# A graph-attention layer on 8 cores: an earlier flag, maxima, ratio and table load, and a core's own rows of x taken from its node order

**Trace summary.** One profiled execution on the slowest core, in us unless ns is written; L12 is line 12 of the kernel. 1 busy time (PEld: TensorE's weight loads), 2 busy tenths in 40 slices (PEclk: granted clock), 3 DMA queues, 4 the chain that ended last, 5 costly groups with the idle time before them and its releaser, 6 DMA issues.

```text
span 50.9 us, 833 instructions; the slowest of 8 cores (49.0 to 50.9 us)
## 1 busy us (share of the span) xinstructions
PE 25.5 (50%) x285; PEld 21.4 (42%) x285; DVE 32.2 (63%) x71; ACT 28.9 (57%) x44; POOL 34.2 (67%) x52
## 2 busy tenths in 40 slices
PE   0360000498593006999679999970898940000000
PEld 0230000304592007999479999960775620000000
DVE  0000396998999910199799969925999849990000
ACT  0570440855799807999994498099994060580000
POOL 3999999999979999999999944973000028600000
PEclk9999999999999999999999999999999999655555
DMA  0299599999899999999998989841000000003000
GB/s 0 49 299 301 84 259 287 325 309 357 274 316 322 335 309 348 361 367 335 316 335 283 332 274 320 320 185 51 0 0 0 0 0 6 0 6 103 13 0 0
DMA packets 2391, 9.90 MB, mean 194 GB/s; under 512 B 273, under 2 KB 530, under 8 KB 1746
## 3 DMA queue, kind: packets, MB, share of 16 engines
q1 hardware_dynamic: 2304, 9.70, 60.8%
q10 hardware_dynamic: 82, 0.13, 1.2%
HBM read 9.70 MB, written 0.13 MB: 193 GB/s over the span
## 4 chain that ended last, share of the span: by engine, by line
DMA 50%; SPq 13%; DVE 8%; ACT 7%; issue 5%; PE 4%; POOL 2%; ACTq 0%; DVEq 0%
DMA adj<-adj_t 50%; SPq L271 11%; ACT word L385 6%; PE acc L319 3%; SPq L269 2%; DVE adj L463 1%; PE acc L322 1%; DVE res L549 1%; POOL total L256 1%; DVE mean_var L535 1%; DVE z L526 1%; DVE z_stats L531 1%; DVE both L516 1%; POOL eps_den L688 1%; ACT below L434 1%
## 5 line engine op out<-in xcount | busy, mean ns | idle before, releaser
L463 DVE SCALAR_TENSOR_TENSOR adj<-early,nd,word 128x512 f32<-128x512 f32 x32 | 22.0, 744 | 6.1 <-ACT word L385 6.0
L319 PE MATMUL acc<-g,adj 128*128 128x130 f16 x128 | 17.5, 233 | 6.6 <-POOL g L632 4.6
L385 ACT ACTIVATE word<-adj 128x1024 uint8<-128x1024 int32 (+2 forms) x12 | 15.9, 1340 | 6.1 <-DMA adj<-adj_t 6.1
L322 PE MATMUL acc<-g,adj 128*128 128x130 f16 x128 | 17.4, 232 | 0.0
L319 PEld LDWEIGHTS acc<-g,adj 128*128 128x128 fp8e4 x128 | 13.2, 105 | 8.2 <-DVE adj L463 4.4
L322 PEld LDWEIGHTS acc<-g,adj 128*128 128x128 fp8e4 x128 | 13.4, 104 | 0.0
L632 POOL TENSOR_TENSOR g<-g 128x520 f16<-128x520 f32 x8 | 8.9, 1139 | 1.4 <-ACT g L390 1.4
L663 POOL TENSOR_TENSOR g<-xs,g 128x512 f32<-128x512 f32 x8 | 8.3, 1060 | 0.1
L251 POOL MEMSET word<- 128x2048 f32 x4 | 7.0, 1794 | 0.0
L475 DVE TENSOR_TENSOR x_a<-xs,acc 128x512 f32<-128x512 f32 x4 | 2.6, 683 | 6.4 <-DMA xs<-x_all 6.4
L256 POOL TENSOR_TENSOR total<-both 128x65 f32<-128x65 f32 x3 | 0.9, 295 | 6.7 <-DVE both L516 6.7
(11 more groups left out here) (62 smaller groups left out, 25.3 us busy)
## 6 DMA issues: line engine op xcount, KB each, us to landing
adj<-adj_t SPq DMA_DIRECT2D x5, 1024.0 KB, 19.4
adj<-adj_t SPq DMA_DIRECT2D x5, 512.0 KB, 10.8
xs<-x_all SPq DMA_DIRECT2D x2, 512.0 KB, 6.4
adj<-adj_t SPq DMA_DIRECT2D x2, 256.0 KB, 25.8
own_t<-x_own_t ACTq DMA_DIRECT2D x1, 128.0 KB, 8.3
own<-x_own SPq DMA_DIRECT2D x1, 128.0 KB, 25.3
out<-res SPq DMA_DIRECT2D x1, 128.0 KB, 1.7
a_row<-a ACTq DMA_DIRECT2D x1, 0.5 KB
```

The costliest lines, as they stand in the source:

```text
L319: nc.tensor.matmul(acc[:, t, 0:2 * W], lanes[:, b, ABOVE_LANE, rows], g[:, 0, b, :, :].rearrange("p h w -> p (h w)"), start=(b == 0), stop ...
L322: return nc.tensor.matmul(acc[:, t, 2 * W:4 * W], lanes[:, b, BELOW_LANE, rows], g[:, 1, b, :, :].rearrange("p h w -> p (h w)"), start=Fal ...
L385: nc.scalar.activation(edge[:, chunk_blocks(c), :], adj[:, chunk_blocks(c), :], ACT.Sign)\
L463: nc.vector.scalar_tensor_tensor(out=code[:, b, :], in0=p_srep, scalar=nd[:, b:b + 1], in1=word[:, b, :], op0=ALU.is_gt, op1=ALU.add).then ...
```

**Timings so far.**

| | before |
|---|---|
| median of 3 runs | 53.84 us (53.74 to 54.71) |
| profiled execution | 53.68 us |
| span of the slowest core in the profile | 50.9 us (all cores: 49.0 to 50.9) |
| busy time of PE / DVE / ACT / POOL | 25.5 / 32.2 / 28.9 / 34.2 us |
| DMA | 9.90 MB, 2391 packets |
| granted TensorE clock, mean | 0.93 |

**Computes.**

```python
# x: (4096, 64) f32, adj: (4096, 4096) int32, a: (128, 1) f32
src, dst = x @ a[:64, 0], x @ a[64:, 0]
e = src[:, None] + dst[None, :]
e = where(e > 0, e, 0.01 * e)                 # leaky relu
e = where(adj > 0, e, -9e15)
h = softmax(e, axis=1) @ x
y = x + h
out = (y - mean(y)) / sqrt(var(y) + 1e-5)     # over the 64 columns
```

**Change tried.** The order of nodes now differs from core to core: the core's own 512 rows are blocks 0 to 3, and the others follow. So `own` is `xs[:, 0:4]`, and it is not loaded; `own_t` is not loaded either, but made by four transposes on TensorE and a copy on ScalarE. The checks are summed after block 29 and the flag is made before the row steps; SyncE reads it before the store. VectorE handles the maxima before its first code, and TensorE forms the sums for `s` before it spreads the maxima. `ratio` is made right after the exponentials and ahead of chunk 2, and the table for the square root is loaded ahead of chunk 6.

```diff
-ACT_ORDER = [("edges", 3), ("high", (0, 0)), ("high", (0, 1)), ("edges", 4), ("s", 0), ("high", (1, 0)), ("high", (1, 1)),
-             ("edges", 5), ("high", (2, 0)), ("high", (2, 1)), ("edges", 6), ("edges", 7), ("high", (3, 0)), ("high", (3, 1)),
-             ("edges", 8), ("ratio", 0), ("edges", 9), ("edges", 10), ("edges", 11)]
+ACT_ORDER = [("ratio", 0), ("edges", 2), ("high", (0, 0)), ("high", (0, 1)), ("edges", 3), ("s", 0), ("edges", 4),
+             ("high", (1, 0)), ("high", (1, 1)), ("edges", 5), ("high", (2, 0)), ("high", (2, 1)), ("root", 0), ("edges", 6),
+             ("high", (3, 0)), ("high", (3, 1)), ("edges", 7), ("edges", 8), ("edges", 9), ("edges", 10), ("edges", 11)]
+CHECKS_AT = 29
-AT = {0: "top turned", 1: "top spread", 14: "s copied"}
+AT = {0: "top spread"}
@@ sync
-            sp.dma_start(own[:, :, :], x_own).then_inc(own_loaded, 16)
-
+
+            sp.wait_ge(flag_ready, 1)
+            is_general = sp.value_load(flag[0:1, 0:1], min_val=0, max_val=1)
             sp.wait_ge(res_by_act, RES_BY_ACT)
             sp.wait_ge(res_by_dve, T - RES_BY_ACT)
             sp.dma_start(out, res[:, :, :]).then_inc(res_stored, 16)
             sp.wait_ge(res_stored, 16)
-            with general(sp):
+            with sp.If(is_general > 0):
@@ tensor
-            pe.wait_ge(own_t_loaded, 16)
+            pe.wait_ge(x_loaded[0], 16)
+            for t in range(T):
+                last = nc.tensor.transpose(p_own_t[:, t * P:(t + 1) * P], xs[:, t, :], ident[:, :])
+            last.then_inc(own_turned, 1)
+            pe.wait_ge(own_t_ready, 1)
             pe.wait_ge(a_ready, 1)
             nc.tensor.matmul(p_srep, a1_rep[:, :], own_t[:, :], start=True, stop=True).then_inc(srep_summed, 1)
...
             nc.tensor.matmul(p_top, ones[0:1, :], log_row[:, :], start=True, stop=False, skip_group_check=True)
-            pe.wait_ge(top_step, 2)
-            nc.tensor.matmul(p_top, ones[0:2, :], top_row[:, :], start=False, stop=True, skip_group_check=True)\
-                .then_inc(top_spread, 1)
             for t in range(T):
                 last = nc.tensor.matmul(p_s[:, t:t + 1], own_t[:, t * P:(t + 1) * P], a1_rep[:, 0:1],
                                         start=True, stop=True)
             last.then_inc(s_summed, 1)
+            pe.wait_ge(top_step, 2)
+            nc.tensor.matmul(p_top, ones[0:2, :], top_row[:, :], start=False, stop=True, skip_group_check=True)\
+                .then_inc(top_spread, 1)
...
+                if b == CHECKS_AT:
+                    pe.wait_ge(checked, 4)
+                    nc.tensor.matmul(p_checks, ones[:, 0:1], checks[:, :], start=True, stop=True).then_inc(checks_summed, 1)
...
-            pe.wait_ge(checked, 4)
-            nc.tensor.matmul(p_checks, ones[:, 0:1], checks[:, :], start=True, stop=True).then_inc(checks_summed, 1)
-
             with general(pe):
@@ scalar
-            act.dma_start(own_t[:, :], x_own_t).then_inc(own_t_loaded, 16)
+            act.wait_ge(own_turned, 1)
+            nc.scalar.copy(own_t[:, :], p_own_t).then_inc(own_t_ready, 1)
             squares(0)
             squares(1)
             edges(0)
             edges(1)
-            edges(2)
...
                 nc.scalar.mul(ratio[:, :], f[:, :], BELOW_BYTE / ABOVE_BYTE).then_inc(ratio_ready, 1)
+            def root_table(_):
                 act.wait_ge(table_loaded, 1)
                 nc.scalar.activation(std[:, 0:1], eps[:, :], ACT.Sqrt).then_inc(table_loaded, 1)
@@ vector
-            dve.wait_ge(srep_summed, 1)
-            until("top turned")
             dve.wait_ge(stats_turned, 1)
             nc.vector.tensor_reduce(top_col[:, :], p_stats, AX_X, ALU.max).then_inc(top_step, 1)
             dve.wait_ge(top_step, 1)
             dve.wait_ge(turns_ready, 5)
-            nc.vector.tensor_scalar(top_row[:, :], turns[:, :], top_col[:, :], None, ALU.mult).then_inc(top_step, 1)
+            dve.wait_ge(consts_ready, 2)
+            nc.vector.scalar_tensor_tensor(out=top_row[:, :], in0=turns[:, :], scalar=top_col[:, :], in1=ones[0:2, 0:4],
+                                           op0=ALU.mult, op1=ALU.mult).then_inc(top_step, 1)
+            dve.wait_ge(srep_summed, 1)
             until("top spread")
             dve.wait_ge(top_spread, 1)
             nc.vector.tensor_copy(top[:, :], p_top).then_inc(top_ready, 1)
-            until("s copied")
-
-            dve.wait_ge(sc_ready, 1)
-            nc.vector.tensor_scalar(s_top[:, :], sc[:, :], top[:, 0:1], MAX_TOP, ALU.add, ALU.min).then_inc(s_top_ready, 1)
+            dve.wait_ge(s_summed, 1)
+            dve.wait_ge(top_ready, 1)
+            nc.vector.tensor_scalar(s_top[:, :], p_s, top[:, 0:1], MAX_TOP, ALU.add, ALU.min).then_inc(s_top_ready, 1)
             until()
...
-                dve.wait_ge(own_loaded, 16)
-                nc.vector.scalar_tensor_tensor(out=z[:, t, :], in0=own[:, t, :], scalar=total[:, t, D:W],
+                nc.vector.scalar_tensor_tensor(out=z[:, t, :], in0=xs[:, t, :], scalar=total[:, t, D:W],
...
+            dve.wait_ge(checks_summed, 1)
+            nc.vector.tensor_reduce(passed[:, :], p_checks, AX_X, ALU.add).then_inc(checks_passed, 1)
+            dve.wait_ge(checks_passed, 1)
+            nc.vector.tensor_scalar(flag[0:1, :], passed[:, :], (T + XH + 1) * P - 0.5, None, ALU.is_lt).then_inc(flag_ready, 1)
+
             for what, t in ROW_ORDER:
                 row_steps[what](t)
-
-            dve.wait_ge(checks_summed, 1)
-            nc.vector.tensor_reduce(passed[:, :], p_checks, AX_X, ALU.add).then_inc(checks_passed, 1)
-            dve.wait_ge(checks_passed, 1)
-            nc.vector.tensor_scalar(flag[0:1, :], passed[:, :], (T + XH + 1) * P - 0.5, None, ALU.is_lt).then_inc(flag_ready, 1)
```

More of the change, by code:

```diff
@@ L76, with gat_layernorm @@
 ROW_STEP = {step: n + 1 for n, step in enumerate(x for x in ROW_ORDER if x[0] not in ("sum", "add", "res"))}
-def gat_layernorm(nc, x_all, adj_t, x_own, x_own_t, a, adj_rows, out):
+def gat_layernorm(nc, x_all, adj_t, a, adj_rows, out):
     NB, D = x_all.shape[0] * x_all.shape[2], x_all.shape[3]
@@ L85, in gat_layernorm @@
     HALF = N // 2
-    R = x_own_t.shape[1]
+    R = adj_rows.shape[0]
     T = R // P
@@ L108, in gat_layernorm @@
         x_a2 = sb("x_a2", [P, XQ, NB // XQ, D], F32)
-        own = sb("own", [P, T, D], F32)
         own_t = sb("own_t", [D, R], F32)
@@ L164, in gat_layernorm @@
         p_srep = early[:, 0, :]
-        p_s = early[:, 1, P:P + T]
+        p_own_t = early[0:D, 3, :]
+        p_s = early[:, 3, 0:T]
         p_stats = early[0:2, 1, 0:P]
@@ L174, in gat_layernorm @@
         a_loaded = sem("a_loaded")
-        own_t_loaded = sem("own_t_loaded")
-        own_loaded = sem("own_loaded")
+        own_turned = sem("own_turned")
+        own_t_ready = sem("own_t_ready")
         adj_loaded = [sem(f"adj_loaded{c}") for c in range(len(CHUNKS))]
@@ L427, in own_s @@
                 nc.scalar.copy(sc[:, :], p_s).then_inc(sc_ready, 1)
-            steps = {"s": own_s, "edges": edges, "high": lambda n: high_part(*n), "ratio": ratio_of_sums}
+            steps = {"s": own_s, "root": root_table, "edges": edges, "high": lambda n: high_part(*n), "ratio": ratio_of_sums}
             for what, n in ACT_ORDER:
@@ L603, in _ @@
                     glink(nc.vector.scalar_tensor_tensor(out=gy[:, 1, :], in0=acc[:, 0, 0:D], scalar=gv[:, 4:5],
-                                                         in1=own[:, t, :], op0=ALU.mult, op1=ALU.add))
+                                                         in1=xs[:, t, :], op0=ALU.mult, op1=ALU.add))
                     glink(nc.vector.tensor_reduce(gv[:, 5:6], gy[:, 1, :], AX_X, ALU.add))
@@ L695, in shares @@
     R = N // CORES
-    NB = N // P
-    x_all = np.ascontiguousarray(x.reshape(P, XH, NB // XH, D).transpose(1, 0, 2, 3))
+    NB, T = N // P, R // P
     cores = []
@@ L700, in shares @@
         rows = slice(core * R, (core + 1) * R)
-        edges = adj[rows].T.reshape(P, NB, R)
+        order = np.arange(N)
+        others = np.concatenate([order[:rows.start], order[rows.stop:]])
+        order = np.concatenate([order[rows].reshape(T, P).T, others.reshape(P, NB - T)], axis=1)
+        edges = adj[rows].T[order]
         cores.append({
-            "x_all": x_all,
+            "x_all": np.ascontiguousarray(x[order].reshape(P, XH, NB // XH, D).transpose(1, 0, 2, 3)),
             "adj_t": np.concatenate([edges[:, FIRST[c]:FIRST[c + 1], :].reshape(-1) for c in range(len(CHUNKS))]),
-            "x_own": np.ascontiguousarray(x[rows].reshape(R // P, P, D).transpose(1, 0, 2)),
-            "x_own_t": np.ascontiguousarray(x[rows].T),
             "a": a,
-            "adj_rows": np.ascontiguousarray(adj[rows]),
+            "adj_rows": np.ascontiguousarray(adj[rows][:, order.reshape(-1)]),
         })
```

**Predicted.** The prediction took the middle as bound by the load of adj and what follows its last large chunk, and the main gain as the end: 53.84 - 2.4 - 0.4 = 51.0 us, range 50.2 to 52.8.

**Outcome.** Change in run time: -5.6%.

| | before | after |
|---|---|---|
| median | 53.79 us (53.12 to 54.75, 10 runs) | 50.74 us (50.13 to 51.65, 10 runs) |
| ratio of the times | | 0.944 (95% interval 0.938 to 0.950) |
| profiled execution | 53.68 us | 50.04 us |
| span of the slowest core in it | 50.9 us | 47.8 us |
| last res of VectorE ends, by core | 43.75 to 45.87 us | 44.1 us on seven cores, 44.4 on one |

The change makes the kernel faster by 5.6%. The medians differ by 3.05 us, the two profiled executions by 3.64 us.

A forecast was written before the change was run, and what follows sets the result against it.

The forecast's parts named there:

- The end of the kernel, priced at 2.4 us: From flag to end: with the flag written near 41 us, SyncE's final wait for TensorE's queue goes, saving 2.4 us.
- the rival that ScalarE or VectorE need as long as TensorE: From flag to end: if either takes as long as TensorE, only 0.4 us stays, giving 53.4 us; no separate chance given.
- The dropped load of own_t, priced at 0.4 us by its bytes: Ahead of adj in the DMA engines: 0.13 MB less at roughly 320 GB/s brings the last large chunk 0.4 us earlier.
- Moving ratio and table gives at most 0.1 us: Middle of the kernel: both run beside VectorE's last eight codes, so an earlier place gains at most 0.1 us.
- the table ahead of chunk 6: Risk on ScalarE: with late maxima, pushes it over 3 us behind the load, giving 55.0 us; chance of slower 0.05.
- g about 1 us more: Products for s ahead of the matmul spreading the maxima make g about 1 us later; VectorE's idle time should absorb it.

**Why the prediction was right, and where its terms were off.**

The prediction was 51.0 us (50.2 to 52.8), faster; 50.74 us was measured. The direction and the main mechanism were right, but several of its terms were not what it took them for, and they partly cancelled: costs that it left out (the later landing of the store, the new place of the table) stood against gains that it left out (SyncE's own read of the flag, a last res 1.5 us earlier). So the mechanism was foreseen, and the closeness of 51.0 to 50.74 is partly luck.

**The end of the kernel, priced at 2.4 us, is the main cause.** The prediction said that TensorE reads the flag late and leaves its branch last, and that an early flag takes this off the end. The kernel before with nothing but the early flag added took 50.20 us in its one undisturbed execution, against 52.41 to 52.79 us for the kernel before on that chip: 2.2 to 2.6 us. In all four of its executions the span of the middle core (46.95 to 47.65 us) was below every one of the kernel before there (48.55 to 49.0 us), 1.9 us between the medians. On that chip the whole change, with both dropped loads put back, took 50.58 us, so the flag alone gave at least as much as the whole change there. In the main comparison the gain is 3.05 us, and what the rest of it comes from was not separated.

Taking the early flag out of the changed kernel cost 3.5 us (54.22 us, against 50.65 us on the same chip for the changed kernel with the load of the turned own rows put back unused). That is more than the flag can have given, since the kernel so made is slower than the kernel before (52.30 and 52.72 us there). The extra lies behind the span, and why the kernel before does not pay it is open.

The branch itself takes 3.3 to 4.2 us on TensorE over the cores of these profiles, against 45 to 72 ns on ScalarE, VectorE and SyncE, so the rival that ScalarE or VectorE need as long as TensorE did not come. The profile pair gives 2.15 us between the store's issue and the end, near the 2.4, but by other parts: 2.2 us of wait gone and 0.85 us of SyncE's own read of the flag, which the prediction left out; 0.6 us less behind the span; and 1.5 us given back by a store that lands in 3.2 us on the slowest core instead of 1.7.

**The store's delay is a new cost.** The prediction took the store as unchanged. A fetch of 16 KB of instructions that follows TensorE's branch now starts between 44.8 and 45.0 us on the slowest core, just ahead of the store, and the store's last packets wait: on every core the last of them starts 0.6 to 0.7 us after the fetch has ended. When TensorE's read was held back by 1.5 us the store landed in 1.7 us on all eight cores. That gained nothing (51.19 us), since TensorE then passed the closing semaphore only at 49.3 us, 2.6 us behind the others. The Trainium skill bears on this in "Runtime: NRT & Kernel Launch", section "Instruction fetch mechanics": each engine fetches its instructions through its own DMA queue in blocks of 16 KiB, and a taken branch out of the fetched window forces a fetch before execution goes on. The trace agrees for TensorE: a packet of 16 KB starts 1.1 us after its branch begins (core 3, 41.2 us), the branch lasts 3.9 us, and a second packet follows at 44.9 us. The packets of the other instruction queue near the end are of 8 KB.

**The dropped load of own_t, priced at 0.4 us by its bytes, is worth nothing that can be measured in the changed kernel.** With it put back that kernel took 50.65 us and with both loads put back 50.58 us (on another chip), against 50.74 us. VectorE's last sixteen codes run for 10.85 us from 28.12 us, and the chunk lands under them.

**The last res came 1.5 us earlier in the profiled pair, and the prediction had 0.4.** The last large chunk had landed late in the profiled execution of the kernel before (its signs start at 31.15 to 33.27 us over the cores). With the same loads, and only the early flag added, they start at 30.20 to 32.39 us in an execution on another chip (one with two cores held up), and there the undisturbed times of the kernel before are 52.41 to 52.79 us and not 53.79. So the later landing looks like a matter of the chip or the execution. What part of it the dropped loads have on the chips of the main comparison was not tried and stays open.

**"Moving ratio and table gives at most 0.1 us" missed that the new place costs.** The step read only the old place, where the prediction was right that they lay under VectorE's codes. It named the table ahead of chunk 6 as a risk only, at more than 3 us, and put nothing for it into the sum. In the new place, 1.5 us of table load and its first use stand ahead of chunk 6's signs on a ScalarE that is already the last to release VectorE. VectorE idles 1.65 us there on every core. With the table behind the last chunk the kernel took 49.61 us, 1.0 us less than the changed kernel with one unused load put back on that chip (50.65 us).

**The maxima did not come later.** The prediction gave g about 1 us more, as eight small products stand ahead of the spread of the maxima. These products (1.86 us) now run from 11.55 us, while VectorE prepares the maxima, where they ran from 13.84 us before; the maxima are copied at 13.97 us against 13.95 us, and the first product of g and adj starts at 19.36 us against 19.49 us. But the wait is not gone: from the end of the statistics to the copy of the maxima it takes 3.3 us on every core now, and VectorE idles up to 1.6 us of it for TensorE; before it took 2.3 to 4.2 us by core, with codes in between. Between the two cores compared it is 1.0 us longer, as predicted, and is hidden since VectorE could start on the second half of x 1.0 us earlier (7.89 against 8.89 us). Over all cores the first product starts at 19.34 to 19.58 us, before at 19.34 to 20.28.

**What to carry to other kernels.**

When all engines read a flag and branch at the end, look at how long the branch takes on each queue, and let the engine whose branch is long take it while others still work; then look at what its instruction fetches meet, and count what lies behind the span: two kernels with spans of 49.4 and 49.5 us took 51.1 and 54.3 us. Before moving a table load off a late place, check that the late place costs anything, and which engine waits at the new one. And a load that is off the path gives nothing by its bytes; ask first whether the next engine is still waiting for it.

**What the runs showed of the hardware that was not expected.**

- TensorE needed 3.3 to 4.2 us for the branch at the end of this program, and more after it: in one kernel it passed the closing semaphore 7.2 us after its branch began. How much of this shows depends on the kernel: 1.7, 2.2 and 4.8 us were spent behind the span in three kernels that differ only in when the flag is made and read, and 2.8 us in the kernel before.
- A fetch of instructions holds up the kernel's own store: 2.1 to 3.7 us to landing with it ahead, 1.7 to 1.8 without, over all profiled kernels and cores.
- A `tensor_scalar` of 128x4 on VectorE, placed while GpSimd works without a gap, took 0.76 to 0.80 us on six cores of the kernel with the early flag alone and 4.01 and 6.21 us on the two others; in the kernel before it took 0.22 to 0.80 us on all eight. On the core with 6.21 us it ended at 31.95 us, when GpSimd's run of instructions ended:

```profile
25.42 2.11 POOL L666 TENSOR_TENSOR g<-xs,g 128x512 f32<-128x512 f32 x2
27.46 4.47 POOL L635 TENSOR_TENSOR g<-g 128x520 f16<-128x520 f32 x4
32.02 0.32 POOL L679 TENSOR_SCALAR checks<-sc,top 128x4 f32<-128x4 f32 x1
```

  The changed kernel makes the same 128x4 result near 14 us and reads it from PSUM (`p_s`) and not from SBUF (`sc`); there it took 0.22 us on all eight cores of each of the six profiled kernels that do so. Which of the two differences does it was not tried. The Trainium skill says in "SBUF — State Buffer", section "Who interferes with whom", that `tensor_scalar` can take the port pair that VectorE shares with GpSimd, and that the one that issues second is blocked. The trace agrees in kind; here the instruction ended only with the sixth of GpSimd's in a row, the first of which had already begun.
